# Placement of identity products and of statistics in the last stage of an attention and FFN kernel

## The edit

On GpSimd the first 8 of the 16 tiles are computed ahead of the last batch's inverse root. On TensorE the identity products of batches 2 and 3 go ahead of the chain's first turn, with a wait for the attention's maxima; the two halves of the last batch's gate product follow steps 0 and 1 (they followed 1 and 2), and the identity products of batch 0 stay in the third gap. On DVE the statistics of batches 6 and 7 and the second half's variances come before the gamma of batch 1, and the second half's coefficients before that of batch 2.

```diff
+            pool.wait_ge(kept, 2 * (B - 1))
+            pool.wait_ge(x_saved, B - 1)
+            normalised_again(range(B * ST // 2))
             inverse_root(B - 1)
             pool.wait_ge(kept, 2 * B)
             pool.wait_ge(x_saved, B)
             pool.wait_ge(post, B * POST_OPS)
-            for i in range(B * ST):
-                pool.tensor_scalar(u_all[:, i * DM:(i + 1) * DM], xs[:, i * DM:(i + 1) * DM], rs_all[:, i:i + 1],
-                                   nm_all[:, i:i + 1], ALU.mult, ALU.add).then_inc(u_ready, 1)
+            normalised_again(range(B * ST // 2, B * ST))
...
+            pe.wait_ge(mx_read, B * NP * MX_OPS)
+            for b in (2, 3):
+                add_u(b)
             turn(0, w8)
...
                 if k:
-                    add_u((2, 3, 0)[k - 1])
+                    if k == 3:
+                        add_u(0)
                     pe.wait_ge(gelu8, 2 * k)
...
-                if k in (1, 2):
-                    gate_mm(B - 1, ps_m[:, 1, :], (k - 1,))
+                if k < 2:
+                    gate_mm(B - 1, ps_m[:, 1, :], (k,))
...
             finish_batch(0)
             stats_of(6)
-            finish_batch(1)
             stats_of(7)
             variances(1)
-            finish_batch(2)
+            finish_batch(1)
             coefficients(1)
-            for b in range(3, B):
+            for b in range(2, B):
                 finish_batch(b)
```

More of the change, by code:

```diff
@@ L407, in _, with normalised_again @@
             pool.wait_ge(pv_done, B * TB)
+            def normalised_again(tiles):
+                for i in tiles:
+                    pool.tensor_scalar(u_all[:, i * DM:(i + 1) * DM], xs[:, i * DM:(i + 1) * DM], rs_all[:, i:i + 1],
+                                       nm_all[:, i:i + 1], ALU.mult, ALU.add).then_inc(u_ready, 1)
+            pool.wait_ge(kept, 2 * (B - 1))
+            pool.wait_ge(x_saved, B - 1)
+            normalised_again(range(B * ST // 2))
             inverse_root(B - 1)
```

## The computation

```python
# x: after attention; xl = layernorm(x) is the input of the block
x_norm = layer_norm(xl, in_gamma, in_beta)
thought = x_norm[:, -1, :] @ agg_w + agg_b          # last row of each batch: 8 x 256
for _ in range(4):
    t = layer_norm(thought, pn_gamma, pn_beta)
    t = gelu(t @ d1_w + d1_b)
    thought = thought + (t @ d2_w + d2_b)
broadcast = (thought @ bc_w + bc_b)[:, None, :]
gate = sigmoid(xl @ gate_w + gate_b)
out = x + layer_norm(xl + gate * broadcast, out_gamma, out_beta)
```

## The kernel as it stood

| what | value |
|---|---|
| median of 3 runs | 1047.16 us (1047.05 to 1047.55) |
| the profiled execution's own time | 1048.71 us |
| its span | 1046.9 us |
| share of the span: PE, DVE, POOL, ACT | 94%, 84%, 77%, 65% |
| TensorE's first turn of the chain (L947) starts | 982.12 us |
| TensorE idle before that, on DVE | 6.24 us |
| GpSimd's 16 tiles (L413) | 9.08 us from 982.51 us |
| the value that starts the gated sums (L1299) | 1018.62 us |
| last identity product or gated sum on TensorE ends | 1031.95 us |
| granted clock, 1020 to 1022 and 1022 to 1024 us | 0.50 and 0.96 |
| first coefficients (L1317, 1030.34 us) | 0.17 us |
| addition of x for batch 3 (L1328, 1038.59 us) | 0.69 us |
| addition of x for batch 7 (L1328) | 1.25 us from 1043.01 us |

### One profiled run, no edit

How to read it: one execution, slowest core, us unless ns; L and a number is a source line. 1 busy time by engine, 2 the same in 40 slices (tenths; PEclk the granted TensorE clock), 3 DMA queues, 4 the chain that set the end, 5 groups by cost and what they waited for, 6 DMA issues and landing times.

```text
span 1046.9 us, 34149 instructions
## 1 busy us (share of the span) xinstructions
PE 988.1 (94%) x14490; PEld 637.8 (61%) x14490; DVE 883.4 (84%) x1143; ACT 677.2 (65%) x1287; POOL 803.9 (77%) x534
## 2 busy tenths in 40 slices
PE   5799999999999999999999999999999999999584
PEld 3446666656666666666666666666666666666374
DVE  7789899797979989798979898898979897988536
ACT  2666766566657766576657666676657665668335
POOL 0579978887889978897879888797889786877523
PEclk9999999999999999999999999999999999999657
DMA  9421111111101111011101111011111130110002
GB/s 335 140 55 27 37 34 43 19 33 33 43 19 28 37 29 44 22 35 34 43 21 37 28 43 28 22 38 29 42 23 38 31 108 19 27 27 8 6 2 81
DMA packets 79374, 45.70 MB, mean 44 GB/s; under 512 B 43831, under 2 KB 75758, under 8 KB 78774
## 3 DMA queue, kind: packets, MB, share of 16 engines
q1 hardware_dynamic: 68534, 36.96, 13.6%
q10 hardware_dynamic: 10688, 6.56, 2.2%
HBM read 17.13 MB, written 2.10 MB: 18 GB/s over the span
## 4 chain that ended last, share of the span: by engine, by line
PE 87%; DVE 5%; ACT 3%; DMA 2%; ACTq 2%; issue 1%; SPq 0%; DVEq 0%
PE ps_s L877 17%; PE ps_s L878 16%; PE ps_o L792 10%; PE ps_m L735 9%; PE ps_o L795 9%; PE ps_o L802 9%; PE ps_x L723 4%; PE ps_x L819 4%; ACTq L517 2%; ACT big L555 1%; DMA plo_all<-wkr_t_dram 1%; PE ps_x L757 1%; PE ps_x L848 1%; DVE mx L1123 1%; PE ps_m L743 1%
## 5 line engine op out<-in xcount | busy, mean ns | idle before, releaser
L233 POOL TENSOR_TENSOR plo_all<-big 128x1024 f16<-128x1024 f32 x320 | 614.5, 1934 | 152.8 <-ACT big L555 150.0
L555 ACT ACTIVATE big<-ps_s 128x512 f32<-128x512 f32 x768 | 451.6, 598 | 259.8 <-PE ps_s L878 225.6
L1123 DVE TENSOR_REDUCE mx<-ps_m 128x2 f32<-128x1024 f32 x384 | 452.1, 1217 | 61.9 <-PE ps_m L735 58.9
L877 PE MATMUL ps_s<-qq,k_hl 128*128 128x512 f16 (+1 forms) x832 | 317.1, 381 | 7.3 <-ACT big L555 6.8
L878 PE MATMUL ps_s<-qq,k_hx 128*128 128x512 f16 (+1 forms) x832 | 316.3, 380 | 0.0
L792 PEld LDWEIGHTS ps_o<-k,big 128*128 128x128 bf16 x3072 | 181.2, 98 | 133.4 <-issue 23.9
L792 PE MATMUL ps_o<-k,big 128*128 128x65 f16 x3072 | 219.3, 193 | 1.9 <-DVE ctx_m L1152 1.8
L802 PE MATMUL ps_o<-k,plo_all 128*128 128x65 f16 x3072 | 218.6, 193 | 1.7 <-POOL plo_all L233 0.8
L795 PE MATMUL ps_o<-k,big 128*128 128x64 f16 x3072 | 219.3, 193 | 0.0
L233 DVE TENSOR_TENSOR plo_all<-big 128x512 f16<-128x512 f32 x128 | 160.9, 1257 | 0.9 <-ACT big L555 0.9
L802 PEld LDWEIGHTS ps_o<-k,plo_all 128*128 128x128 f16 x3072 | 144.8, 97 | 1.9 <-POOL plo_all L233 0.9
(11 more groups left out here) (211 smaller groups left out, 937.6 us busy)
## 6 DMA issues: line engine op xcount, KB each, us to landing
qq<-q_hi SPq DMA_DIRECT2D x128, 32.0 KB, 1.9
qq<-q_hi ACTq DMA_DIRECT2D x128, 32.0 KB, 1.9
qq<-q_lo SPq DMA_DIRECT2D x128, 32.0 KB, 1.9
tables<-kv_dram SPq DMA_DIRECT2D x8, 384.0 KB
xs<-x_dram SPq DMA_DIRECT2D x4, 512.0 KB, 12.8
big<-wq_dram SPq DMA_DIRECT2D x1, 2048.0 KB, 14.6
big<-wo_t_dram SPq DMA_DIRECT2D x1, 2048.0 KB, 18.4
tables<-d_w_dram SPq DMA_DIRECT2D x2, 1024.0 KB, 7.0
```

Of the source, the lines that this page charges most:

```text
L233: eng.tensor_tensor(lo[0:r, c], p[0:r, c], hi[0:r, :], ALU.subtract).then_inc(done, 1)
L555: act.activation(probs(t)[0:r, :], ps_s[0:r, (p * KT + t) % 2, :], ACT.Exp, scale=1.0 / SC).then_inc(p_done, 1)
L877: pe.matmul(ps_s[0:r, j % 2, :], k_hl[par][:, c], qq[p % 4][:, 0, :], start=True, stop=False)
L1123: dve.tensor_reduce(mx[:, col:col + 9:8], ps_m[:, i:i + 2, :], AX.X, ALU.max).then_inc(mx_read, 1)
```

## Timing with the edit

Change in run time: -0.16%.

The changed kernel takes 1045.91 us (median of 11 runs, 1044.79 to 1048.05) against 1047.55 us of the kernel before (11 runs, 1046.54 to 1049.95). The ratio is 0.9984, 95% interval [0.9976, 0.9992]: 1.6 us faster, between 0.8 and 2.5 us. The forecast was 1044.8 us. The gain is clear of noise, but at 0.16% it is smaller than the 0.2% from which the prediction calls a kernel faster.

The account below looks back on a forecast made before the run. Where the change acts, a chain of small dependent steps on TensorE, DVE and ACT was taken to bound the kernel. Gaps 1.8 - clock 0.1 + tail 0.6 = 2.3 us saved, so 1044.8 us; range 1043.8 to 1046.4 us.

Parts of the forecast that it names:

- the gaps: FFN chain: the second and third gaps shrink to 0.48 us like the first, saving 0.46 and 1.34 us, together 1.8 us.
- a clock that had been up in the second one: FFN chain, second gap: its long run of products had briefly lifted the granted clock; some 0.1 us goes back.
- the eight tiles and two sets: Ahead of the FFN chain: GpSimd's first eight tiles and TensorE's two sets fall in idle time; nothing counted.
- a collision with GpSimd: DVE's tail: second coefficients took 1.22 us beside GpSimd's addition of batch 2, against 0.17 undisturbed; 1.05 us return.
- the addition of batch 3: DVE's tail: this addition will meet GpSimd instead and take 1.11 us rather than 0.69, costing 0.42 us.
- One reading: Tail: ACT starts its second half earlier, but DVE isn't waiting for it; no gain counted.
- the moment at which TensorE's clock rises there: Final products: the rise can come earlier or later by chance, widening the range to 1043.8 to 1046.4 us.
- strongest way to a slower kernel: Final products: fewer products ahead make the clock rise late; 7 us at half speed give about 1051.5 us; slower 0.04.
- the favoured case: Whole kernel: faster, chance 0.58, against same 0.38 and slower 0.04; forecast close to the 0.2% bound.

## Review

### Why the prediction was right, and where it was off

**What made the kernel faster.** The main cause is the FFN chain's gaps on TensorE. A gap is the stretch between two steps of the chain in which DVE normalises the 8 rows and TensorE has to turn them; a set is four products that are put there as filler, half a gate product or one batch's identity products. With one set in each gap instead of two in the second and third, DVE waits 0.47 us for the turn of its rows instead of 0.94 and 1.82 us, and the chain, from the first turned input to the value that starts the gated sums, takes 29.19 us instead of 30.90. The prediction counted 0.46 and 1.34 us for the gaps, less 0.1 us for a clock that had been up in the second one: 1.7 us, and 1.71 us came. With the moves on GpSimd and TensorE alone the kernel took 0.9977 [0.9966, 0.9988] of the time before, and with the new order of DVE's tail alone 0.9995 [0.9986, 1.0004]. With the second half of the gate product put into the third gap, which then held two sets, its wait was 1.82 us again and the chain 1.35 us longer, while the second gap, then empty, stayed at 0.48 us from the end of DVE's operation to the read-back. One set fits beside DVE's normalisation at no cost; a second one is paid.

**Where the chain's figure was luck.** The mechanism held, but that the sum came so close rests on when the clock rose in the kernel before. In its profile the granted clock went from 0.50 to 1.00 in the second gap. With the tail alone reordered, and so the same products in the chain, it rose in the third; the waits were 1.82 and 1.49 us and the chain took 31.40 us. Against that profile the same moves would be worth 2.21 us.

**Work moved ahead of the chain was free.** The prediction counted nothing for the eight tiles and two sets moved there. From the first statistics of the last rows to the first turned input, 9.31 us before became 9.33 us.

**The tail.** This is the stretch from DVE's first multiplication by gamma to the end of its last addition. The prediction read DVE as occupied throughout, so that only a collision with GpSimd could be saved: 1.05 us back on the second coefficients (a small DVE operation for batches 4 to 7), 0.42 us lost on the addition of batch 3, 0.6 us net. It was 0.47 us, from 12.62 to 12.15 us. The coefficients fell from 1.22 to 0.17 us as said. The mis-sized term is the addition: it took 1.26 us, not 1.11, so it lost 0.57 us. The 1.11 us came from batch 5, whose addition started 0.69 us into GpSimd's; that of batch 3 now starts 0.56 us into one. In both kernels every DVE addition that met one of GpSimd's ended 0.54 to 0.56 us after it, so the earlier it starts, the longer it takes. One reading was off without consequence: DVE did wait for ACT once in the kernel before, about 0.14 us ahead of batch 5's gamma product, but the addition behind it is 0.15 us longer in the changed kernel, and the two cancel.

With the second coefficients put back behind batch 2's gamma they took 1.22 us again, and the tail 12.63 us. There the coefficients ended at 1035.81 us and GpSimd's addition at 1035.79 us. In the changed kernel the gamma product of batch 7, which reads one operand from PSUM, took its usual 0.68 us although GpSimd's addition ran beside it from 1040.36 us on. The Trainium skill (SBUF — State Buffer, section on who interferes with whom) says that a DVE instruction with two SBUF inputs and a GpSimd instruction that reads SBUF exclude each other, and the later one waits for the other's end. These times agree. In the timed runs the tail's half microsecond doesn't show: the kernel with the moves alone, 0.9977 of the time before, is no slower than the changed kernel's 0.9984.

**The final products.** These are the identity products and gated sums between the start value and the first multiplication by gamma. The prediction left the moment at which TensorE's clock rises there out of the sum, as chance, and put it into the range. In the profiled pair it took 0.55 us of the gain: the clock rose 4.7 us after the start value instead of 3.5 us. Fewer products in the chain, the prediction's strongest way to a slower kernel, could have been the reason, but the runs speak for chance. With the same products in the same order, the kernel before had the rise at 3.5 us and the kernel with only the tail reordered at 5.8 us; the three with the thinned gaps had it at 4.3, 4.7 and 5.8 us, and the one with two sets back in the third gap at 3.0 us. With one profile of each, a small effect of the gaps isn't excluded. (The sum of that way to slower is off: 7 us on 1044.8 us make 1051.8 us, not 1051.5.) That leaves 1.71 + 0.47 - 0.55 = 1.63 us in the profiled pair, without the 0.46 us by which attention happened to end earlier.

**The size.** The forecast was 2.3 us, the runs give 1.6 us with an interval of 0.8 to 2.5 us. The time fell as forecast and lies in the range; the favoured case, over 0.2% with a chance of 0.58, was missed by 0.04%. In the profiled pair the clock (0.55 us) and the tail's addition (about 0.15 us) make up the remaining 0.7 us; how much of it is spread in the timed runs, these can't tell.

### What to carry to other kernels

Work that fills an engine's wait in a chain is free only up to the length of that wait: compare the filler with the time that the partner engine takes per gap, and put what doesn't fit into idle time ahead of the chain. On an engine that is busy nearly throughout, an earlier start of another engine's work brings little; look for instructions that take several times their usual duration, and for the engine that runs beside them. When most of such a gain is under 0.3%, read it between two events of the trace, since the runs' own spread is as large.

### What the runs showed of the hardware

How much the clock's moment moves, and what it costs, went beyond what was expected. Over the profiles of the six kernels the granted clock in the final products rose from 0.50 to 1.00 (1.2 to 2.4 GHz) 3.0, 3.5, 4.3, 4.7, 5.8 and 5.8 us after the start value, and the time from that value to the first gamma product was 12.76, 13.02, 13.40, 13.57, 14.12 and 14.11 us: about half a microsecond per microsecond of delay, (14.12 - 12.76) / (5.8 - 3.0). One microsecond of delay thus costs as much as the whole tail's order gains (0.47 us). The rise in the chain's gaps moved too: in the second gap in the kernel before, in the third with the tail alone reordered, with equal products. In the other four kernels, which have at most one set in the second gap, the granted clock stayed at 0.50 from 985 to 1016 us. The Trainium skill (TensorE: Matmul & The Clock Gate, Part 1) says that the same kernel meets the change of clock at different points from run to run. These profiles agree: for one order of products the rise moved by 2.3 us.
